# A Mamba-2 block with a feed-forward part on one core: all four scans of a block in one run between the x and the gate units

## The diff under test

TensorE issues both x units of the next block, then all four scans of the present one, then the two gate units, each followed by a transposition. The masked matrix gets eight slots in place of four. The first two sequences' decays and masked matrices of a block, and the decay of one head of the third, are made in the block before it; those of block 0 ahead of the loop. `x_times_dt` of the second half moves into the block that uses it, behind the next block's first three taps. On ScalarE the weight split moves to the front of the block, on GpSimd ahead of the output weight. At a group's end the first two chunks of `rest` and the first square move from the burst into the last block.

```diff
-        m_sb = sb("m_sb", [P, 4, SC])
+        m_sb = sb("m_sb", [P, 8, SC])
...
             def one(k, par, kk, g, ahead=2, last=False):      # ScalarE
                 nxt = 1 - par
-                decay(k, 0)
+                decay(k, 2, heads=(1,))
+                if ahead == 2:
+                    split_hi(k + 11, nxt)
+                decay(k, 3)
+                if ahead:
+                    act.wait_ge(prm_done, k + 11)
+                    x_tap0(k + 1, 0, nxt)
...
-                decay(k, 2)
-                if ahead == 2:
-                    split_hi(k + 11, nxt)
-                if ahead:
+                    decay(k + 1, 0, heads=(0,))
+                    x_tanh(k + 1, 1, nxt)
+                    decay(k + 1, 0, heads=(1,))
                     gate_tanh(k + 1, 0, nxt)
...
                 if ahead:
-                    gate_tanh(k + 1, 1, nxt)
+                    decay(k + 1, 1, heads=(0,))
                 if last:
                     y_hi(g, 1)
+                    square(g, 0)
+                if ahead:
+                    decay(k + 1, 1, heads=(1,))
+                    decay(k + 1, 2, heads=(0,))
+                    gate_tanh(k + 1, 1, nxt)
...
             def one(k, par, g, ahead=True, last=False):       # VectorE
                 nxt = 1 - par
+                for b in (2, 3):
+                    for h in range(2):
+                        score(k, b, h)
                 if ahead:
+                    for s in range(1, TAPS):
+                        x_tap(k + 1, 0, s, nxt)
+                x_times_dt(k, 1, par)
+                if ahead:
+                    x_tap(k + 1, 1, 1, nxt)
+                    x_tap(k + 1, 1, 2, nxt)
+                    x_silu(k + 1, 0, nxt)
+                    x_tap(k + 1, 1, 3, nxt)
                 dve.wait_ge(wo_in[par], (k - par) * 8 + 16)
+                y_skip(k, 0, par)
                 if ahead:
                     x_silu(k + 1, 1, nxt)
+                y_skip(k, 1, par)
                 if ahead:
+                    dve.wait_ge(g_in, (g + 1) * 16 + 16 if last else g * 16 + 16)
+                    score(k + 1, 0, 0)
+                    score(k + 1, 0, 1)
+                    x_times_dt(k + 1, 0, nxt)
                     gate(k + 1, 0, nxt)
+                    score(k + 1, 1, 0)
+                if last:
+                    rest(g, 0)
+                    rest(g, 1)
+                if ahead:
+                    score(k + 1, 1, 1)
+                    if not last:
+                        gate(k + 1, 1, nxt)
...
             def one(k, par, g, ahead=True):                   # TensorE
+                for j in range(2):
+                    pe.wait_ge(out_free, g * TT + (j + 1))
+                    if ahead:
+                        unit(k + 10, par, j)
                 pe.wait_ge(ms_done, g * TT + 1)
                 for b in range(BATCH):
-                    if b < 2:
-                        pe.wait_ge(out_free, g * TT + (b + 1))
-                    if b > 0:
-                        scan(k, b - 1, par)
-                    if ahead:
-                        unit(k + 10, par, b)
-                        if b >= 2:
-                            turn(k + 1, b - 2, 1 - par)
-                scan(k, BATCH - 1, par)
+                    scan(k, b, par)
+                if ahead:
+                    for q in range(2):
+                        unit(k + 10, par, 2 + q)
+                        turn(k + 1, q, 1 - par)
```

More of the change, by code:

```diff
@@ L150, in late_down @@
             return x_hi[:, n - LATE, 0:HID], x_lo[:, n - LATE, 0:HID]
-        block = ctx.enter_context(nc.Block())
         def group_loop(engine):
             return nc.Fori(0, NG - 1, engines=bass.OrderedEngineSet([engine.engine]), hint_back_edge=True)
+        block = ctx.enter_context(nc.Block())
         def r(ap):
@@ L384, in one @@
             def one(k, par, kk, g, ahead=True):
+                if ahead:
+                    split_lo(k + 11, 1 - par, 1024, 5)
                 pool.wait_ge(wo_hi_done, k + 1)
@@ L387, in one @@
                                    wo_hi[:, bass.ds(kk, 1), :], ALU.subtract).then_inc(wo_lo_done, 2)
-                if ahead:
-                    split_lo(k + 11, 1 - par, 1024, 5)
                 gated(k, 0, par, kk, g)
@@ L529, in one @@
                                scale=wo_raw[:, par, HID:HID + 1]).then_inc(wo_scaled, 1)
-                if ahead:
-                    act.wait_ge(prm_done, k + 11)
-                    x_tap0(k + 1, 0, nxt)
-                decay(k, 1)
                 act.wait_ge(wo_scaled, k + 1)
@@ L552, in one, with square @@
                 if ahead:
-                    gate_tanh(k + 1, 1, nxt)
+                    decay(k + 1, 1, heads=(0,))
                 if last:
                     y_hi(g, 1)
+                    square(g, 0)
[3 more added lines that the diff above has]
+                    gate_tanh(k + 1, 1, nxt)
+            def square(g, t):
+                act.wait_ge(red_done, g * TT + (t + 1))
+                act.activation(sq[:, :, :], y_sb[:, :, t * P:(t + 1) * P], ACT.Square).then_inc(sq_done, 1)
             def burst(g, final=False):
[L558 to L562, removed]
                 if final:
@@ L568, in burst @@
                         y_hi(g, 2 * t + 2)
-                        square(t + 1)
+                        square(g, t + 1)
                         y_hi(g, 2 * t + 3)
@@ L590, in _ @@
             act.wait_ge(stair_done, 6)
+            decay(0, 0)
+            decay(0, 1)
+            decay(0, 2, heads=(0,))
             with group_loop(act) as g:
@@ L780, in _ @@
             x_times_dt(0, 0, 0)
-            x_times_dt(0, 1, 0)
             def score(k, b, h):
@@ L787, in score @@
                 dve.wait_ge(exp_done, k * 8 + (u + 1))
-                dve.scalar_tensor_tensor(m_sb[:, u % 4, :], df[:, u % 2, 0:SC], 1.0, g_sb[:, b, :],
+                dve.scalar_tensor_tensor(m_sb[:, u, :], df[:, u % 2, 0:SC], 1.0, g_sb[:, b, :],
                                          ALU.min, ALU.mult).then_inc(m_done, 1)
@@ L793, in y_skip, with rest @@
                 x = x_act[:, par, q * HALF:(q + 1) * HALF]
-                dve.wait_ge(diag_done, k * 4 + (2 * q + 4))
+                dve.wait_ge(diag_done, k * 4 + (2 * q + 6))
                 dve.scalar_tensor_tensor(x, x, wo_raw[:, par, HID + 1:HID + 2], yp[:, q, :],
                                          ALU.mult, ALU.add).then_inc(y_free, 1)
+            def rest(g, c):
+                t, b0 = chunk_tile(c)
+                dve.wait_ge(yhi_done, g * (2 * TT) + (c + 1))
+                dve.tensor_tensor(r(yt_lo[:, c % 2, :, :]), y_sb[:, b0:b0 + 4, t * P:(t + 1) * P],
+                                  yt_hi[:, c % 2, :, :], ALU.subtract).then_inc(ylo_done, 1)
@@ L798, in one @@
             def one(k, par, g, ahead=True, last=False):
                 nxt = 1 - par
[L800 to L813, removed]
@@ L814, in one @@
-                if ahead:
-                    x_times_dt(k + 1, 0, nxt)
-                score(k, 3, 0)
+                for b in (2, 3):
+                    for h in range(2):
+                        score(k, b, h)
+                if ahead:
+                    for s in range(1, TAPS):
[6 more added lines that the diff above has]
+                    x_tap(k + 1, 1, 3, nxt)
@@ L817, in one @@
                 dve.wait_ge(wo_in[par], (k - par) * 8 + 16)
-                if last:
-                    y_skip(k, 0, par)
+                y_skip(k, 0, par)
                 if ahead:
                     x_silu(k + 1, 1, nxt)
-                score(k, 3, 1)
+                y_skip(k, 1, par)
                 if ahead:
+                    dve.wait_ge(g_in, (g + 1) * 16 + 16 if last else g * 16 + 16)
+                    score(k + 1, 0, 0)
+                    score(k + 1, 0, 1)
+                    x_times_dt(k + 1, 0, nxt)
@@ L824, in one @@
                     gate(k + 1, 0, nxt)
[L825 to L829, removed]
-            def burst(g, final=False):
[L832 to L836, removed]
+                    score(k + 1, 1, 0)
@@ L842, in sum_squares @@
                                       ALU.add).then_inc(red_done, 1)
-                rest(0)
-                rest(1)
+                sum_squares(0)
                 if not final:
                     gate(g * GB + GB, 1, 0)
[L848 to L851, removed]
                 if final:
@@ L860, in burst @@
                     if t + 1 < TT:
-                        rest(2 * t + 2)
+                        rest(g, 2 * t + 2)
                         sum_squares(t + 1)
@@ L867, in burst @@
                     if t + 1 < TT:
-                        rest(2 * t + 3)
+                        rest(g, 2 * t + 3)
                     if final:
@@ L902, in _ @@
             dve.wait_ge(acc_in, 16)
+            dve.wait_ge(g_in, 16)
+            for b in range(2):
+                for h in range(2):
+                    score(0, b, h)
             with group_loop(dve) as g:
```

(4 more changed lines are left out.)

## What the kernel has to compute

```python
zxbcdt = hidden_states @ in_proj_w.T               # (4, 256, 512) -> gate, x, B, C, dt
xBC = silu(causal_conv(xBC, 4 taps) + conv_b)      # x: 128 heads of 64; B, C: 8 groups of 128
dt = softplus(dt + dt_bias);  Adt = -exp(A_log) * dt
# chunked scan; with sums over the whole sequence it equals, for head h and token i:
#   y[i] = sum over j <= i of (C[i] . B[j]) * exp(cum[i] - cum[j]) * dt[j] * x[j]  +  D * x[i]
y = y * silu(gate)
y = rms_norm(y in 8 groups of 1024) * norm_w
out = y @ out_proj_w.T
x = layernorm(x + out);  x = layernorm(x + ffn(x))
```

## Where the time went without the edit

| what | before |
| --- | --- |
| median of three runs | 1769.61 us (1769.25 to 1770.24) |
| the profiled execution: time, span | 1771.14 us, 1769.3 us |
| TensorE busy (matmul) | 1725.4 us, 98% |
| TensorE weight loads | 1307.2 us, 74% |
| VectorE busy | 1313.5 us, 74% |
| ScalarE busy | 992.0 us, 56% |
| GpSimd busy | 540.4 us, 31% |
| granted TensorE clock, mean | 0.995 |
| TensorE's share of the chain that ended last | 83% |

### One profiled run, no edit

How to read it: one execution, slowest core, us unless ns; L and a number is a source line. 1 busy time by engine, 2 the same in 40 slices (tenths; PEclk the granted TensorE clock), 3 DMA queues, 4 the chain that set the end, 5 groups by cost and what they waited for, 6 DMA issues and landing times.

```text
span 1769.3 us, 33348 instructions
## 1 busy us (share of the span) xinstructions
PE 1725.4 (98%) x8672; PEld 1307.2 (74%) x8672; DVE 1313.5 (74%) x2040; ACT 992.0 (56%) x1985; POOL 540.4 (31%) x460
## 2 busy tenths in 40 slices
PE   7798999999999999999999999999999999899998
PEld 5687777777777777777777777777777777688876
DVE  5987788688868886888688868886888678873235
ACT  5355676467646764675477547654765476532221
POOL 2544443144313431343134313431343134210000
PEclk9999999999999999999999999999999999999999
DMA  4125444054405440544054405440543054202100
GB/s 155 60 90 160 128 117 118 13 129 119 113 13 130 120 110 13 131 123 107 13 133 121 107 13 133 120 107 16 131 121 106 18 130 112 72 34 66 43 24 36
DMA packets 175551, 159.58 MB, mean 90 GB/s; under 512 B 68896, under 2 KB 151072, under 8 KB 175392
## 3 DMA queue, kind: packets, MB, share of 16 engines
q1 hardware_dynamic: 175520, 159.22, 34.2%
HBM read 150.23 MB, written 8.91 MB: 90 GB/s over the span
## 4 chain that ended last, share of the span: by engine, by line
PE 83%; issue 4%; ACT 1%; DVE 1%; POOL 1%; ACTq 0%; POOLq 0%; DVEq 0%
PE ip L1001 46%; PE ip L1148 20%; PE yp L1098 10%; PE ip L1205 3%; PE tr L1076 3%; DVE red L841 1%; POOL work L381 1%; PE yp L1141 1%; ACT df L514 0%; ACT df L512 0%; DVE work L750 0%; ACT work L487 0%; ACT yt_hi L522 0%; ACT wo_hi L536 0%; PE tr L1122 0%
## 5 line engine op out<-in xcount | busy, mean ns | idle before, releaser
L1001 PE MATMUL ip<-x_hi,w_hi 128*128 128x512 f32 x1264 | 527.8, 418 | 3.3 <-DVE xc L691 1.7
L1001 PE MATMUL ip<-x_hi,w_lo 128*128 128x512 f32 x1264 | 502.5, 398 | 0.0
L1001 PE MATMUL ip<-x_lo,w_hi 128*128 128x512 f32 x1264 | 500.3, 396 | 0.0
L691 DVE SCALAR_TENSOR_TENSOR xc<-ip,prm,xc 128x510 f32<-128x510 f32 (+2 forms) x432 | 319.7, 740 | 166.9 <-ACT xc L441 165.7
L1001 PEld LDWEIGHTS ip<-x_hi,w_hi 128*128 128x128 f32 x1264 | 237.8, 188 | 91.5 <-issue 43.8
L1001 PEld LDWEIGHTS ip<-x_hi,w_lo 128*128 128x128 f32 x1264 | 238.7, 189 | 56.6
L788 DVE SCALAR_TENSOR_TENSOR m_sb<-df,g_sb 128x384 f32<-128x384 f32 x512 | 276.4, 550 | 5.2 <-ACT df L514 2.6
L1001 PEld LDWEIGHTS ip<-x_lo,w_hi 128*128 128x128 f32 x1264 | 239.8, 190 | 47.1
L441 ACT ACTIVATE xc<-ip,prm 128x512 f32<-128x512 f32 x144 | 111.9, 777 | 237.2 <-PE ip L1001 224.2
L512 ACT ACTIVATE df<-cum_i,neg_cum_j 128x256 f32<-128x256 f32 x512 | 239.2, 467 | 7.2 <-issue 5.5
L381 POOL TENSOR_TENSOR work<-work 128x512 f32 (+1 forms) x128 | 170.1, 1329 | 220.2 <-DVE work L795 219.4
(11 more groups left out here) (113 smaller groups left out, 2082.3 us busy)
## 6 DMA issues: line engine op xcount, KB each, us to landing
w_raw<-in_pack SPq DMA_DIRECT2D x64, 514.5 KB, 3.6
wo_raw<-out_pack SPq DMA_DIRECT2D x64, 257.0 KB, 3.6
cum_i<-cum_scratch SPq DMA_DIRECT2D x128, 128.0 KB, 2.4
cum_i<-cum_scratch SPq DMA_DIRECT2D x128, 112.0 KB, 2.4
cum_i<-cum_scratch SPq DMA_DIRECT2D x128, 96.0 KB, 2.2
cum_i<-cum_scratch SPq DMA_DIRECT2D x128, 80.0 KB, 2.2
cum_i<-cum_scratch SPq DMA_DIRECT2D x128, 64.0 KB, 2.3
g_scratch<-work SPq DMA_DIRECT2D x8, 768.0 KB, 3.7
```

Source lines behind the costliest of these rows:

```text
L691: dve.scalar_tensor_tensor(o[:, :, s:], i[:, :, :L - s], prm[:, par, col + 3 - s:col + 4 - s], o[:, :, s:], ALU.mult, ALU.add).then_inc(co ...
L1001: last = pe.matmul(bank, r(w[:, par, at:at + P]), r(x[:, c, q * HALF:(q + 1) * HALF]), start=(n == 0), stop=(n == 3 * KC - 1))
```

## On the chip

The edit saved 2.2% of the run time.

The changed kernel takes 1730.72 us, median of four runs (1730.23 to 1732.03), against 1769.86 us for the kernel before, now also the median of four (1769.25 to 1770.24): the ratio is 0.978 with a 95% interval of 0.9766 to 0.9795.

The account below looks back on a forecast made before the run. The prediction took the block loop to be bound by TensorE, 98% busy. From 1769.6 us it took 12 for changes of work and 6 for group ends, added 1.5 for a wait for xs: about 1753 us, range 1741 to 1773.

Parts of the forecast that it names:

- the saving per block: TensorE's block loop: four exits and two entries, 0.58 us, become 0.39 us, saving 0.19 us a block, 12 us in all.
- the late starts seen around a scan: TensorE's units around each scan: 0.09 us lost entering the scan, and the unit behind it 0.10 us late.
- The wait at the groups' ends: TensorE's 0.8 us wait for first column sums should go, as the square is made inside the last block: 6 us.
- The wait for `xs`: Ahead of scan 2, mid-run: xs now follows the next block's three taps; thin slack, 1 to 2 us off the gain.
- the chain: From the last gate unit's end through tanh, decays, weight split, first tap and three taps to xs: about 7.6 us.
- TensorE's arrival at the third scan: TensorE reaches the scan needing the second half's xs about 7.8 us after the last gate unit's end.
- The forecast's way to a slower kernel: Chain to xs takes 0.5 us longer, TensorE idles ahead of scan 2 every block: near 1780 us; slower given 0.22.
- The weight split: ScalarE, between the decays and the first tap: counted as 1.0 us of the time to xs.

## Looking back

### Why the prediction was right in direction and wrong in size

**The main cause of the 39.1 us: three separate scan stretches fewer in each block, at 0.345 us each.** Scans are short matmuls with small weights between the long projections; a stretch is a number of scans in one piece between two projections. A stretch of n scans costs TensorE 0.345 us plus 0.65 us a scan: 0.99 us for one, 1.64 for two, 2.29 for three, 2.94 for four, each read where nothing is waited for. The kernel before paid the 0.345 us four times a block, the changed one pays it once: 1.03 us a block, 66 us in 64 blocks. A wait for `xs`, which VectorE makes only after the next block's taps, takes back 0.35 to 0.6 us a block; with `xs` made ahead of the taps the kernel took 1706.3 us, 24.5 us less than the changed kernel and 63 less than the kernel before, near the 66 of the price. With two of the four scans then put back between the projections, three stretches in place of one, it took 1758.8 us: 52.5 us more, of which 44 are the price; the other 8 are a unit that starts late and new waits. What the wait leaves of the gain, 66 - 24.5 = 41.5, is within 3 us of the measured 39.1.

**The step that failed was the saving per block, forecast at 0.19 us (12 us in all), against 1.03 us (66).** It counted as cost only the late starts seen around a scan, 0.09 us ahead and 0.10 behind, and took the 0.80 us between as the scan's own pace, which a run of four would keep. In a run the pace is 0.65 us, so 0.15 us of the 0.80 is part of leaving a scan. The same step took the 0.53 us from a transposition's start to a scan's start as the transposition's own, and added 0.10 for an exit. With a projection behind it a transposition takes 0.43 us, exit and all. By these terms the new block's scans and transpositions come to 3.39 + 1.26 = 4.65 us; without a wait they take 2.94 + 0.86 = 3.80. The rows of before couldn't settle it: 8 records between two starts 0.81 us apart can't tell a pace from an exit, and only a stretch of another length can.

**The wait at the groups' ends, forecast to go (6 us), stayed.** It was 0.80 us in each group and is 0.46 to 0.93 now, 4.4 us in place of 5.6 over seven groups. The square (`sq`) is indeed made early, but VectorE, which sums it into `red`, has two chunks of rest (`yt_lo`) and one more masked matrix ahead of that in its program. At the end of one group of the changed kernel:

```profile
461.63 1.06 ACT L561 ACTIVATE sq<-work 128x1024 f32<-128x1024 f32 x1
...
462.33 1.28 DVE L804 TENSOR_TENSOR yt_lo<-work,yt_hi 128x512 fp32r<-128x512 f32 x2
463.53 0.55 DVE L791 SCALAR_TENSOR_TENSOR m_sb<-df,g_sb 128x384 f32<-128x384 f32 x1
464.00 1.96 DVE L845 TENSOR_REDUCE red<-sq 128x128 f32<-128x1024 f32 x1
```

The square is done at 462.69, the sums start at 464.00 and end at 465.96. The forecast moved the producer and didn't follow the consumer's own queue.

**The wait for `xs`, forecast at 1 to 2 us in all, cost about 24.** The mechanism was named rightly, and the chain came out well: 7.6 us from the last gate unit's end to `xs` (its terms add up to 7.5), and 7.56 by the trace of the changed kernel (602.32 to 609.88). What was off is TensorE's arrival at the third scan: 7.8 us had been summed with the slow scans and transpositions, and it is 7.43, since TensorE saves the very time that the forecast didn't see. The third scan then starts 0.22 us after `xs` ends, which the sum left out. A slack of 0.2 us became a lack of 0.35 in most blocks and of 0.6 in others. The forecast's way to a slower kernel, a wait of this size ahead of the third scan in every block, did come about in nearly all of them; it didn't lead to 1780 us since far more was saved elsewhere.

So two mis-sized terms had opposite signs: the saving on changes of work was over five times the forecast's 12 us, and the loss about 16 times its 1.5. The weight split, also put in that chain, isn't what holds it inside the groups: with ScalarE's split moved behind the first tap a group took 171.1 us, as in the changed kernel, and most of the 4.3 us gained lies in the first block. That the gain might come from masked matrices made early doesn't hold: TensorE's idle time ahead of scans for them was 5.3 us in all in the kernel before, and the changed kernel with the first scan put back between the x units keeps them as early and took 1751.9 us, 21 us more.

What stays open: why leaving and entering such a stretch costs 0.345 us. The weight loads pause 0.36 us between a projection and a stretch (0.17 us where a transposition stands ahead of it) and 0.17 us between a stretch and a projection, with `xs` late or early. The stretch's load and first matmul start together (608.45 in the changed kernel), while projections have their load a matmul ahead (loaded 611.67, multiplied 611.90). The Trainium skill, "TensorE: Matmul & The Clock Gate", section "Step-by-step: what each phase is for", says that the engine pulls a weight load ahead of running matmuls when the rows don't conflict or the load goes to the background. The trace agrees for projections. Whether the weights' width, the operand type or the half-array targets stop it at a change was not tried.

### What to carry to other kernels

Where TensorE is the bound and busy all the time, count its changes between long matmuls and short ones with small weights, and price a change from stretches of different lengths, not from gaps around one. When a change makes TensorE faster, redo the slack of everything that it meets on its way with its new arrival times: a producer that was just in time is now late in every round. Look for short waits in the weight loads' rows, since matmul rows overhang and hide a good part of a gap of 0.35 us; and after moving an operation earlier on one engine, check what stands ahead of its consumer in the consumer's own program.

### What the runs showed of the hardware

- A stretch of n scans (per scan four matmuls of 64 weight columns, two of 256 and two of 128 moving columns, 8 records) between projections takes 0.99, 1.64, 2.29 and 2.94 us for n of 1, 2, 3 and 4, at a mean granted clock of 0.99 (the 2.4 GHz level).
- Four transpositions of 128 columns between projections take 0.43 us.
- A matmul view without a wait can hold one of 0.35 us: the run of 3.30 us showed none, and took 2.94 us when its operand came early. Of that wait 0.22 us lie under the modelled end of the matmul ahead, which leaves an idle time of 0.13 us between the records (609.97 to 610.11).
- TensorE's busy share says nothing of this: 98%, 97% and 97% at 1769.9, 1730.7 and 1706.3 us.
